# Projection stage: another order of ScalarE's and TensorE's operations, fewer operations at the root, a clipping chain woven into group 0

**Trace summary.** One profiled execution on the slowest core, in us unless ns is written; L12 is line 12 of the kernel. 1 busy time (PEld: TensorE's weight loads), 2 busy tenths in 40 slices (PEclk: granted clock), 3 DMA queues, 4 the chain that ended last, 5 costly groups with the idle time before them and its releaser, 6 DMA issues.

```text
span 467.7 us, 11206 instructions
## 1 busy us (share of the span) xinstructions
PE 300.5 (64%) x4161; PEld 207.9 (44%) x4161; DVE 337.2 (72%) x1136; ACT 256.4 (55%) x576; POOL 139.3 (30%) x132
## 2 busy tenths in 40 slices
PE   5798999777064555647999896530017977898300
PEld 4454555463032444535767675430014655676300
DVE  0038589898999797763656555989987867687884
ACT  1222333223266857767999984754244566657734
POOL 2000719281546636640000002411010246462400
PEclk9788666557577888765999999965557999899855
DMA  4538210000100111110222342100000000000033
GB/s 113 139 91 201 75 45 2 1 1 1 26 25 1 27 25 25 38 39 23 66 75 70 103 124 84 38 1 0 1 0 0 2 1 1 1 1 0 1 91 90
DMA packets 34978, 19.27 MB, mean 41 GB/s; under 512 B 3473, under 2 KB 34098, under 8 KB 34930
## 3 DMA queue, kind: packets, MB, share of 16 engines
q1 hardware_dynamic: 34592, 18.49, 15.4%
q10 hardware_dynamic: 338, 0.15, 0.1%
HBM read 11.98 MB, written 6.65 MB: 40 GB/s over the span
## 4 chain that ended last, share of the span: by engine, by line
issue 29%; DVE 23%; PE 15%; POOL 13%; SPq 7%; DMA 6%; ACT 5%; DVEq 0%; ACTq 0%; POOLq 0%
PE ps L1762 6%; DMA Vb<-v_scratch 4%; PE ps L1772 2%; DMA x_st<-in_x_dram 2%; POOL QK L682 2%; ACT X L896 2%; PE ps L1749 2%; SPq L507 2%; POOL Pb L682 1%; POOL UP L662 1%; DVE R L1342 1%; PE ps L1581 1%; POOL X L631 1%; POOL QK L731 1%; POOL QK L726 1%
## 5 line engine op out<-in xcount | busy, mean ns | idle before, releaser
L861 ACT ACTIVATE Pb<-ps 128x1024 f32<-128x1024 f32 x64 | 61.9, 1022 | 6.2 <-PE ps L1749 5.7
L771 ACT ACTIVATE hsT<-ps 128x32 f32<-128x32 f32 x128 | 25.2, 197 | 69.0 <-PE ps L1581 69.0
L1677 PE MATMUL ps<-ident,UP 128*128 128x128 f32 x64 | 13.6, 355 | 64.6 <-issue 35.8
L1581 PE MATMUL ps<-hsT,wh_sb 128*32 128x32 f32 x1016 | 40.5, 234 | 6.1 <-ACT hsT L771 3.5
L716 POOL TENSOR_TENSOR QK<-QK,ada 128x512 f32<-128x512 f32 x8 | 11.8, 1478 | 98.8 <-DVE QK L1327 98.7
L1581 PEld LDWEIGHTS ps<-hsT,wh_sb 128*32 128x32 f32 x1016 | 24.6, 128 | 36.3 <-ACT hsT L771 34.8
L1677 PEld LDWEIGHTS ps<-ident,UP 128*128 128x128 f32 x64 | 9.6, 183 | 69.6 <-issue 44.6
L1221 DVE COPY x_st<-ps 128x512 f32<-128x512 f32 x32 | 22.1, 692 | 24.1 <-PE ps L1762 24.1
L1762 PE MATMUL ps<-Pb,Vb 128*32 128x128 f32 x1024 | 36.3, 285 | 3.9 <-DMA Vb<-v_scratch 3.3
L1700 PE MATMUL ps<-wqkv_sb,uT 128*128 128x384 f32 x64 | 30.2, 609 | 12.5 <-ACT uT L795 10.3
L1830 PEld LDWEIGHTS ps<-w_sb,Pb 128*128 128x128 f32 x256 | 31.3, 192 | 6.7 <-issue 6.7
(11 more groups left out here) (259 smaller groups left out, 814.1 us busy)
## 6 DMA issues: line engine op xcount, KB each, us to landing
v_scratch<-Vaug SPq DMA_DIRECT2D x16, 144.0 KB, 2.5
Vb<-v_scratch SPq DMA_DIRECT2D x32, 72.0 KB, 2.1
x_st<-in_x_dram SPq DMA_DIRECT2D x32, 64.0 KB, 2.4
X<-in_x_dram SPq DMA_DIRECT2D x16, 128.0 KB, 3.6
o_scratch<-ob SPq DMA_DIRECT2D x32, 64.0 KB, 2.1
out_dram<-X SPq DMA_DIRECT2D x16, 128.0 KB, 2.5
ada<-ada_scratch SPq DMA_DIRECT2D x4, 384.0 KB, 5.6
U<-o_scratch SPq DMA_DIRECT2D x8, 128.0 KB, 2.7
```

The costliest lines, as they stand in the source:

```text
L771: A.activation(hsT[par][:, s * N:(s + 1) * N], ps[:, par, s * N:(s + 1) * N], ACT.Tanh).then_inc(h_ready, 1)
L861: A.activation(Pb[par][:, 2 * hf:2 * hf + 2, :, :].rearrange("p g j q -> p (g j q)"), ps[:, bank:bank + 2, :].rearrange("p g c -> p (g c)" ...
L1581: ins = mm(ps[c:c + 32, par, s * N:(s + 1) * N], wh_sb[:, c:c + 32], rhs, start=False, stop=s == STEPS - 1, skip_group_check=True)
L1677: ins = turn(ps[:, bank, k * P:(k + 1) * P], UP[par][:, k, 0:D], ident[:, :])
```

**Timings so far.**

| what | value |
|---|---|
| median of 3 runs | 467.95 us (467.68 to 469.57) |
| profiled execution | 469.46 us, span 467.7 us |
| mean granted TensorE clock | 0.78 |
| busy over the span: TensorE, VectorE, ScalarE, GpSimd | 64%, 72%, 55%, 30% |
| VectorE busy in 173.2 to 203.4 us | 23.65 of 30.20 us |
| ScalarE busy in 173.2 to 203.4 us | 22.09 of 30.20 us |
| TensorE busy in 173.2 to 203.4 us | 16.68 of 30.20 us |
| GpSimd busy in 173.2 to 203.4 us | 16.53 of 30.20 us |

**Task.**

```python
def plin(x, w, b):   return expmap0(logmap0(x) @ w + b)
def _to_heads(p):
    t = logmap0(p).reshape(B, S, H, HD) * (BETA_H / BETA_N)
    return expmap0(jnp.transpose(t, (0, 2, 1, 3)))
xn = layer_norm(logmap0(x))
xm = expmap0(xn * (1 + sc_msa) + sh_msa)
q, k, v = (_to_heads(plin(xm, w, b)) for w, b in ((w_q, b_q), (w_k, b_k), (w_v, b_v)))
qt, kt, vt = (logmap0(q), logmap0(k), logmap0(v))
scores = jnp.einsum('bhqd,bhkd->bhqk', qt, kt) / math.sqrt(HD)
```

**Patch.** ScalarE's project(j) gets a new order. The copy of q's high part (first_part(.., 0)) moves from the end of group j to the start of group j + 1, ahead of its squares; that of k (first_part(.., 1)) comes behind the squares of group j + 1. One copy of transposes (copy_d) stands ahead of the root and three behind it; before, two stood ahead, with the copy of uT before them. The copy of uT now is that of group j + 2, at the end. TensorE transposes tiles 2 and 3 of group j - 2, then makes all four products of group j + 1, then transposes tiles 0 and 1 of group j - 1; its loop is written out. VectorE no longer clamps the sums before the root, the root has the scale 1/CLIP^2, and the three operations on the root's result become one, on its 12 sums by tile alone. The clipping chain of groups 2 and 3 gives only its two sums before the states of group 7; the rest is woven into group 0, four steps at a time. The transposes of group 0's u and of w1 lie in the last recurrent group, and the product of w1 with itself (w1_products) stands behind the first products.

```diff
--- before.py
+++ after.py
@@ -773,14 +773,19 @@
             by_pairs(act, group)
 
 
-            act.wait_ge(all_w, (10 + ROWG + CHUNKS) * 16)
-            act.wait_ge(w1T_ps, 1)
-            A.activation(w1T[:, :, 0:D], ps[:, 5, :].rearrange("p (c d) -> p c d", c=CHUNKS), ACT.Copy).then_inc(w1T_copied, 1)
-            A.activation(w1T[:, :, D], b1[:, :], ACT.Copy).then_inc(w1T_copied, 1)
-            act.wait_ge(gram_ps, 1)
-            A.activation(W1G[:, 0:D], ps[:, 6, 0:D], ACT.Copy).then_inc(gram_copied, 1)
-            A.activation(W1G[:, D:D + 1], ps[:, 6, D:D + 1], ACT.Copy, scale=2.0).then_inc(gram_copied, 1)
-            A.activation(B1S[:, :], ps[:, 6, D + 1:D + 2], ACT.Copy).then_inc(gram_copied, 1)
+            def copy_w1T():
+
+                act.wait_ge(all_w, (10 + ROWG + CHUNKS) * 16)
+                act.wait_ge(w1T_ps, 1)
+                A.activation(w1T[:, :, 0:D], ps[:, 7, :].rearrange("p (c d) -> p c d", c=CHUNKS), ACT.Copy).then_inc(w1T_copied, 1)
+                A.activation(w1T[:, :, D], b1[:, :], ACT.Copy).then_inc(w1T_copied, 1)
+
+            def copy_gram():
+
+                act.wait_ge(gram_ps, 1)
+                A.activation(W1G[:, 0:D], ps[:, 6, 0:D], ACT.Copy).then_inc(gram_copied, 1)
+                A.activation(W1G[:, D:D + 1], ps[:, 6, D:D + 1], ACT.Copy, scale=2.0).then_inc(gram_copied, 1)
+                A.activation(B1S[:, :], ps[:, 6, D + 1:D + 2], ACT.Copy).then_inc(gram_copied, 1)
 
             def square_u(j, par, store, stored, summed, squared):
                 act.wait_ge(stored, j + 1)
@@ -799,31 +804,48 @@
                 act.wait_ge(d_ps, TILES * j + k + 1)
                 A.activation(*d_places(j, k), ACT.Copy).then_inc(d_copied, 1)
 
-            def project(j, par, last=False):
+            def squares_qkv(j, par):
+
                 for k in range(TILES):
                     act.wait_ge(t_done, TILES * j + k + 1)
                     if k == 0:
 
                         act.wait_ge(hs_ready, j)
                     A.activation(SQT[:, :, k, :], Tq[par][:, :, k, :], ACT.Square).then_inc(sqt_done, 1)
-                if not last:
-                    copy_uT(j + 1, 1 - par, 1 - par, uT_ps, qkv_ps, TILES * j, uT_copied)
-                lag, lag2 = (not (isinstance(j, int) and j < n) for n in (1, 2))
-                if lag2:
+
+            def roots(j):
+
+                act.wait_ge(hs_ready, j + 1)
+                A.activation(HR[:, :], HS[:, :], ACT.Sqrt, scale=1.0 / CLIP ** 2).then_inc(hr_sqrt, 1)
+
+            def first_part(j, par, i):
+
+                if i:
+                    act.wait_ge(fk_ready, j + 1)
+                else:
+                    act.wait_ge(f_ready, j + 1)
+                    act.wait_ge(d_ps, nn(TILES * (j - 1)))
+                A.activation(QK12[par][i][:, :, 0, :], heads(par, i), ACT.Copy).then_inc(q1_done, 1)
+
+            def project(j, par):
+
+                if j > 0:
+                    first_part(j - 1, 1 - par, 0)
+                squares_qkv(j, par)
+                if j > 0:
+                    first_part(j - 1, 1 - par, 1)
+                else:
+                    copy_gram()
+                if j > 1:
                     copy_d(j - 2, 2)
+                roots(j)
+                if j > 1:
                     copy_d(j - 2, 3)
-                act.wait_ge(hs_ready, j + 1)
-                A.activation(HR[:, :], HS[:, :], ACT.Sqrt).then_inc(hr_sqrt, 1)
-                if lag:
+                if j > 0:
                     copy_d(j - 1, 0)
                     copy_d(j - 1, 1)
-
-                act.wait_ge(f_ready, j + 1)
-                act.wait_ge(d_ps, nn(TILES * (j - 1)))
-                for i in range(2):
-                    if i:
-                        act.wait_ge(fk_ready, j + 1)
-                    A.activation(QK12[par][i][:, :, 0, :], heads(par, i), ACT.Copy).then_inc(q1_done, 1)
+                if j + 2 < GROUPS:
+                    copy_uT(j + 2, par, par, uT_ps, qkv_ps, TILES * (j + 1), uT_copied)
 
             def centred_u(j, par):
 
@@ -834,15 +856,19 @@
                     ins = A.activation(U0[par][:, k, :], X1[:, j * GW + k * D:j * GW + (k + 1) * D], ACT.Identity, scale=LA[:, n], bias=LB[:, n])
                 ins.then_inc(u0_last, 1)
 
-            copy_uT(0, 0, 0, uT_ps, qkv_ps, 0, uT_copied)
+            for u in range(2):
+                copy_uT(u, u, u, uT_ps, qkv_ps, 0, uT_copied)
+            copy_w1T()
             for j in range(GROUPS):
-                project(j, j % 2, last=j == GROUPS - 1)
+                project(j, j % 2)
                 if j == 1:
                     for u in range(2):
                         centred_u(GROUPS - 2 + u, u)
                 if j == 2:
                     for u in range(2):
                         square_u(GROUPS - 2 + u, u, U1, u_stored, uss_done, squ_done)
+            for i in range(2):
+                first_part(GROUPS - 1, 1, i)
             copy_d(GROUPS - 2, 2)
             copy_d(GROUPS - 2, 3)
 
@@ -1123,8 +1149,8 @@
                 if i < GROUPS // 2 - 2:
                     copy_xT(2 * i + 4)
                 states(2 * i + 2, 0, i + 2)
-                if i:
-                    run(clip_pair(i - 1))
+                if i == 1:
+                    run(clip_pair(0))
 
             copy_xT(0)
             copy_xT(1)
@@ -1133,6 +1159,8 @@
             add_ada()
             for i in range(GROUPS // 2 - 1):
                 pair(i)
+            late_clip = clip_pair(GROUPS // 2 - 3)
+            some(late_clip, 2)
             states(GROUPS - 1, 1, GROUPS // 2)
 
 
@@ -1150,6 +1178,9 @@
                 hd.start(j)
                 for k in range(TILES):
                     dve.wait_ge(qkv_ps, TILES * j + k + 1)
+                    if k == 0 and j == 1:
+
+                        dve.wait_ge(gram_ps, 1)
                     if k == 0:
 
                         dve.wait_ge(v_ready, nn(j - 1))
@@ -1162,8 +1193,7 @@
                 dve.wait_ge(v_ready, j)
                 hs, tot = HS[:, 0:NH], HS[:, NH:]
                 yield from hd.link(V.reduce_sum(hs, SQT[:, :, :, :].rearrange("p a k (h d) -> p (a k h) d", d=HD), AX.X))
-                yield from hd.link(V.reduce_sum(tot, hs.rearrange("p (a h) -> p a h", h=H), AX.X))
-                V.tensor_scalar(HS[:, :], HS[:, :], EPS2, None, ALU.max).then_inc(hs_ready, 1)
+                V.reduce_sum(tot, hs.rearrange("p (a h) -> p a h", h=H), AX.X).then_inc(hs_ready, 1)
                 yield
                 if not (isinstance(j, int) and j == 0):
                     repeat_parts(j - 1, 1 - par)
@@ -1171,9 +1201,7 @@
 
                 dve.wait_ge(hr_sqrt, j + 1)
                 rh, rt = HR[:, 0:NH], HR[:, NH:]
-                hd.add(V.tensor_scalar(rh, rh, 1.0 / CLIP, None, ALU.mult))
-                yield from hd.link(V.tensor_scalar(rt, rt, 1.0 / CLIP, 1.0, ALU.mult, ALU.max))
-                yield from hd.link(V.tensor_scalar(rt, rt, 1.0 / BETA_UP, None, ALU.mult))
+                yield from hd.link(V.tensor_scalar(rt, rt, 1.0, 1.0 / BETA_UP, ALU.max, ALU.mult))
                 yield from hd.link(V.tensor_tensor(rh.rearrange("p (a h) -> p a h", h=H), rh.rearrange("p (a h) -> p a h", h=H),
                                             rt.unsqueeze(2).broadcast_to([P, 3 * TILES, H]), ALU.max))
                 V.reciprocal(hs, rh).then_inc(hr_ready, 1)
@@ -1188,9 +1216,14 @@
                 for _ in second:
                     some(first, each)
 
-            chain = norm_pair(GROUPS // 2 - 1)
-            weave(chain, project(0, 0), 3)
-            weave(chain, project(1, 1), 3)
+            def late_chains():
+
+                yield from late_clip
+                yield from norm_pair(GROUPS // 2 - 1)
+
+            chain = late_chains()
+            weave(chain, project(0, 0), 4)
+            weave(chain, project(1, 1), 4)
             run(chain)
             chain = clip_pair(GROUPS // 2 - 2)
             weave(chain, project(2, 0), 2)
@@ -1619,9 +1652,7 @@
 
                 if c == 0:
                     pe.wait_ge(all_w, (10 + ROWG + CHUNKS) * 16)
-                if c == 0:
-                    pe.wait_ge(ada_used, 2)
-                ins = turn(ps[:, 5, c * P:(c + 1) * P], w1_sb[:, c * P:(c + 1) * P], ident[:, :])
+                ins = turn(ps[:, 7, c * P:(c + 1) * P], w1_sb[:, c * P:(c + 1) * P], ident[:, :])
                 if c == CHUNKS - 1:
                     ins.then_inc(w1T_ps, 1)
 
@@ -1654,6 +1685,16 @@
                         ada_piece(ada_at[s])
                     if last and s in x_at:
                         w1_transpose(x_at[s])
+                    if last and s in product_at:
+                        u_transpose(0, 0, product_at[s])
+
+            def u_transpose(j, par, k):
+
+                if k == 0:
+                    pe.wait_ge(up_ready, j + 1)
+                ins = turn(ps[:, par, k * P:(k + 1) * P], UP[par][:, k, 0:D], ident[:, :])
+                if k == TILES - 1:
```

(39 more changed lines are left out.)

**Effect.** Slower: a run takes 1.4% more time than it did.

The changed kernel takes 475.93 us (median of 4 runs, 472.61 to 478.08), beside 468.76 us for the kernel before (median of 4 runs, the three above and one of 474.17 us): a ratio of 1.0143, 95% interval 1.0102 to 1.0183. It is slower by about 1.4%, where 458 us were predicted.

The account below looks back on a forecast made before the run. No engine was taken as full in projection; each group was a ring through VectorE and ScalarE. About 8 us from seven intervals plus 2 to 3 us at the start gave about 10 us off: 458 us, range 453 to 463.

Parts of the forecast that it names:

- the squares would wait for q's copy alone: Projection stage, ScalarE: with the new order the squares wait only for q's copy, put at 0.8 us earlier.
- the root would follow its sums: Projection stage, ScalarE: the root, before behind two copies of transposes, follows its sums, about 1.1 us earlier.
- the fewer operations of VectorE: Projection stage: fewer clamp and scaling operations take some 0.6 us more off VectorE.
- the new ring through ScalarE: Projection groups: copies of parts, transposes, uT and q, then squares, precede the next sums; estimated at about 9.1 us.
- 1.2 us would be won per group: Projection groups: of 2.5 us won, some 1.2 us remain per group because of the ring through ScalarE.
- seven intervals would win about 8 us: Projection stage: seven intervals between scalings of q, two with woven chains, together give about 8 us.
- the groups with woven chains are set by VectorE: Projection intervals with woven chains, counted as two: VectorE sets their length; group 0 likewise bounded by VectorE's woven chain.
- the start would give 2 to 3 us net: Start of projection: last states 6.4 us earlier, partly given back in group 0; 2 to 3 us net.
- the stages behind only shift: Stages after the projection: they should only move forward; no gain of their own was counted.
- The way given to the other side: Projection: three transpose copies behind the root delay q's copy and squares, about 0.6 us more per group; 472 us; slower 0.06.

**Why the prediction was wrong.**

The main cause of the slowdown: the new order puts ScalarE's copy of the transposed u of group j + 2 (u is the input of that group's products with the q, k, v weights) at the end of group j, ahead of the squares of group j + 1. That u is clipped on GpSimd behind the scaling of k and v, which can start only with the factors of group j. So each plain group (one without a chain of VectorE woven in, and with a later u to copy) became one closed ring through four engines: factors, scaling of k (1.58 us), scaling of v (1.07), clipping of u (1.03), its transposes (1.11), its copy (0.60), q's copy (0.62), squares (1.75), sums (1.75 and 0.35), repeats and factors; 12.4 us a group in place of 10.3. ScalarE sat idle 20.1 us in five such waits from 129 to 209 us, against 1.9 us in two before. Three runs show it is this. With this one copy put back behind the squares, the changed kernel went from 1.0143 to 0.9905 of the time of the kernel before (463.1 us). With GpSimd's clipping put ahead of the scaling of k and v, and nothing else touched, it went to 0.9818 (459.1 us). With this one copy moved in the same way in the kernel before, that kernel became slower by 1.65% (475.9 us). TensorE's clock does not explain the longer ring: over groups 5 and 6 its mean granted clock was lower in the changed kernel (0.73, against 0.84 and 0.83), but TensorE's part in the ring, the transposes of u, took 1.11 us in both kernels.

The steps of the prediction, one by one:

- That the squares would wait for q's copy alone and start 0.8 us earlier, and that the root would follow its sums, 1.1 us earlier: half right. The root came right behind its sums (0.04 us after the last of them), and from the start of the sums to the scaling of q a plain group took 4.78 us, not 6.33: 1.55 us won, where the earlier root and the fewer operations of VectorE had been put at 1.1 and 0.6. But the squares waited for the copy of u; in a plain group they came 5.18 us behind the end of the scaling of q, not 1.50 us.
- The estimate that the new ring through ScalarE (copies of parts and of transposes, the copy of u, q's copy, squares, sums) needs 9.1 us: this is the step that failed. It listed the copy of u among the ring's operations, but nothing that this copy waits for. In the old place, behind the squares, that wait cost ScalarE at most 1.0 us. In the new place the clipping of u belongs to the same turn of the ring: it starts 2.6 us after the factors (behind the scalings of k and v), and its transposes are done after 4.8 us. The ring that bound was this one, 12.4 us, and not that of the copies. How the 9.1 us were added up is not written out; with the wait gone an interval of 8.22 us was measured, so the estimate of that ring was too long as well.
- That 1.2 us would be won per group: borne out in part once the wait is gone. With u clipped first, the intervals of groups 3, 5, 6 and 7 were 10.19, 9.15, 8.22 and 7.91 us, against 10.47, 10.39, 10.30 and 9.43 us before: 0.3, 1.2, 2.1 and 1.5 us won, some of it perhaps by GpSimd's new order itself. With the copy put back instead, they won 0.5, 0.4, 0.7 and 0.1 us.
- That seven intervals would win about 8 us, two of them with chains of VectorE woven in: the working does not hold. Three intervals have such chains (1, 2 and 4), and 8 us is what all seven would give at 1.2 us each. With u clipped first the seven won 5.14 us together.
- That the groups with woven chains are set by VectorE: right for group 1 (VectorE busy 11.20 of its 11.82 us). In group 4 the length hardly moved (12.85 us, against 12.91), but that is chance: VectorE's work there fell from 12.29 to 10.36 us, and the squares came 5.18 us behind the end of the scaling of q, the same wait as in the plain groups; with u clipped first the interval was 11.92 us. For group 2 it is wrong (19.96 us, against 15.36). There a second operation had come ahead of the squares: eight centring operations of ScalarE, 3.17 us, called between two groups, now precede q's and k's copies, which used to stand in front of them. With these moved behind k's copy the kernel took 471.1 us, and group 2 was 2.87 us shorter; with u clipped first and the centring left where it was, group 2 was 2.96 us shorter. The wait and the centring cost this only together.
- That the start would give 2 to 3 us net: right, 2.62 us from the end of the recurrence to the scaling of q in group 0; counted from there the last states came 6.41 us earlier, and group 0 with its woven chain took 3.79 us of it back.
- That the stages behind only shift: right within 2.3 us (10.56 to 9.96 us up to the first scores, 253.80 to 252.16 us behind them, both shorter).
- The way given to the other side, 472 us through copies of transposes behind the root, named the right place on ScalarE (what stands ahead of the next q copy and squares) but the wrong operation. With these copies left behind the root and only GpSimd's order changed, the loss was gone.

With the centring moved, group 2 stays 1.73 us above its old interval. The trace puts 0.60 us of this ahead of the squares, where ScalarE still waits 4.10 us for u, and 1.13 us behind them, where four operations of VectorE took 1.19, 1.50, 1.35 and 1.23 us beside GpSimd's modulation (0.17, 0.42, 0.28 and 0.17 us without it). That the later modulation is the reason for this last part is read from the trace; no run tests it.

**What to carry to other kernels.**

When an operation is moved in the order of an engine that works strictly in sequence, price what it waits for in its new place, not its duration: everything behind it inherits that wait. Follow each wait back through all engines to the value it comes from, and ask whether that value depends on the very result that the operations behind it produce; then the move has closed a ring. The ring can also be opened at the producer, by its order on another engine, with the consumer left where it is: here the reordered GpSimd gave 459.1 us, the copy put back 463.1 us. And a call placed "between two groups" changes its meaning when operations of the first group are moved into the second.

**What the runs showed of the hardware.**

Small operations of VectorE became several times longer while GpSimd worked on tensors in SBUF: in group 2 of the changed kernel an operation on 8 numbers a partition took 1.19 us beside a modulation of 1.26 us, against 0.17 us elsewhere; the same held for the woven clipping steps of group 0 (1.02 and 1.12 us) and for a copy of 512 16-bit elements (1.35 us, else 0.28). Not every operation did: VectorE's sums over 1536 numbers a partition took 1.75 us beside GpSimd's split of q and k (group 2 of the changed kernel) as well as with GpSimd idle (group 0). The Trainium skill's page "SBUF — State Buffer", section "SBUF: two separate sides", says that GpSimd shares a pair of ports with those operations of VectorE that run in a two-port mode or read two inputs from SBUF, that whichever starts first holds the pair for its whole instruction, and that the other waits. The traces agree, in that the long operations on 8 numbers named here end 0.03 to 0.04 us after the operation of GpSimd that had begun before them. So weaving a short chain into a group is not priced by its own 0.17 us a step where GpSimd is busy beside it.
